# Two front stages of a transformer chain become one, with the context kept on chip

**Profiler page.** One profiled execution on the slowest core, in us unless ns is written; L12 is line 12 of the kernel. 1 busy time (PEld: TensorE's weight loads), 2 busy tenths in 40 slices (PEclk: granted clock), 3 DMA queues, 4 the chain that ended last, 5 costly groups with the idle time before them and its releaser, 6 DMA issues.

```text
span 1101.6 us, 17658 instructions; the slowest of 8 cores (1093.5 to 1101.6 us)
## 1 busy us (share of the span) xinstructions
PE 853.0 (77%) x6354; PEld 466.3 (42%) x6354; DVE 778.6 (71%) x1242; ACT 657.2 (60%) x1252; POOL 137.0 (12%) x369
## 2 busy tenths in 40 slices
PE   5553987483577777686767878978899999999997
PEld 5432675251333232333423333444455555555553
DVE  5643522347998789898789999647587687788770
ACT  0232312160275858585555887966587787788786
POOL 0011006220311211212101001011100000100000
PEclk9966989575598889998788999989999999999998
DMA  4397930512213131314020212133143224232200
GB/s 109 109 168 169 228 71 4 151 52 75 58 27 76 42 79 35 86 54 98 20 85 2 62 40 56 30 76 89 32 102 79 57 46 97 47 73 62 59 2 5
DMA packets 75384, 77.45 MB, mean 70 GB/s; under 512 B 10259, under 2 KB 66899, under 8 KB 73171
## 3 DMA queue, kind: packets, MB, share of 16 engines
q1 hardware_dynamic: 75298, 76.33, 29.0%
HBM read 52.33 MB, written 23.86 MB: 69 GB/s over the span
## 4 chain that ended last, share of the span: by engine, by line
PE 41%; ACT 14%; DVE 10%; issue 7%; DMA 7%; SPq 2%; POOL 1%; ACTq 0%; DVEq 0%; POOLq 0%
PE net_psum L1107 14%; PE net_psum L1061 9%; PE net_psum L1080 9%; ACT net_probs L1233 9%; ACT net_below L1220 3%; DMA k_cross<-net_side_parts 3%; PE net_psum L1088 2%; DVE net_rest L1325 2%; DVE net_top_a L1321 2%; DVE net_partial L1335 2%; DVE net_top_b L1341 1%; DVE net_stat_s L1335 1%; DMA net_side_in<-ctx_normed 1%; DMA net_side_in<-ctx_turned 1%; PE net_psum L1182 1%
## 5 line engine op out<-in xcount | busy, mean ns | idle before, releaser
L1233 ACT ACTIVATE net_probs<-net_psum,net_exp_bias_plain 128x512 f32<-128x512 f32 (+1 forms) x464 | 282.7, 690 | 56.0 <-PE net_psum L1080 55.4
L1335 DVE TENSOR_REDUCE net_partial<-net_psum 128x1 f32<-128x512 f32 (+1 forms) x416 | 251.8, 662 | 66.0 <-PE net_psum L1061 65.8
L1080 PE MATMUL net_psum<-qs_cross,ks_cross 128*128 128x256 bf16 (+1 forms) x1248 | 229.6, 279 | 35.9 <-ACT net_probs L1233 21.5
L1061 PE MATMUL net_psum<-ks_cross,qs_cross 128*128 128x512 bf16 (+1 forms) x768 | 218.6, 354 | 46.2 <-DVE net_rest L1325 32.6
L1107 PE MATMUL net_psum<-net_probs,net_values_x 128*32 128x256 f32 (+1 forms) x2496 | 171.5, 389 | 17.3 <-ACT net_probs L1233 15.3
L1080 PEld LDWEIGHTS net_psum<-qs_cross,ks_cross 128*128 128x128 bf16 (+1 forms) x1248 | 107.0, 100 | 145.1 <-ACT net_probs L1233 69.4
L1233 ACT ACTIVATE net_probs<-net_psum,net_exp_bias_topk 128x512 f32<-128x512 f32 (+1 forms) x208 | 133.5, 685 | 41.6 <-PE net_psum L1088 40.4
L1321 DVE MAX8 net_top_a<-net_psum 128x8 f32<-128x1601 f32 x64 | 116.7, 1823 | 21.2 <-PE net_psum L1061 21.0
L1220 ACT ACTIVATE net_below<-net_psum 128x512 bf16<-128x512 f32 (+1 forms) x208 | 115.4, 599 | 15.2 <-PE net_psum L1080 14.9
L1341 DVE MAX8 net_top_b<-net_rest 128x8 f32<-128x1601 f32 x64 | 116.9, 1827 | 1.8
L1325 DVE MATCH_REPLACE8 net_rest<-net_top_a,net_psum 128x1601 f32<-128x1601 f32 x64 | 116.3, 1817 | 0.6 <-issue 0.6
(11 more groups left out here) (260 smaller groups left out, 920.9 us busy)
## 6 DMA issues: line engine op xcount, KB each, us to landing
ks_cross<-k_cross SPq DMA_DIRECT2D x72, 300.2 KB
net_values_x<-v_cross SPq DMA_DIRECT2D x12, 432.0 KB, 3.5
k_cross<-net_side_parts SPq DMA_DIRECT2D x24, 192.0 KB
qs_cross<-q_parts SPq DMA_DIRECT2D x24, 150.0 KB, 6.8
v_cross<-net_side_rows SPq DMA_DIRECT2D x24, 144.0 KB
q_parts<-w_mod_sb SPq DMA_DIRECT2D x15, 192.0 KB, 2.2
q_parts<-w_first_sb SPq DMA_DIRECT2D x15, 192.0 KB
k_cross<-ctx_parts SPq DMA_DIRECT2D x6, 384.0 KB, 7.3
```

The costliest lines, as they stand in the source:

```text
L1061: last = pe.matmul(out[:, at:at + c1 - c0], qs[l][g][0:ROWS_ALL, h, qt * 128:qt * 128 + 128], ks[l][g][0:ROWS_ALL, h, c0:c1], start=True, ...
L1080: last = pe.matmul(bank("st", l, n, u)[0:p, i * width:(i + 1) * width], ks[l][g][0:ROWS_ALL, h, c * 128:c * 128 + p], qs[l][g][0:ROWS_ALL, ...
L1233: act.activation(probs[0:p, slot["probs", l, n, c][0], q0:q0 + BANK], bank("st", l, n, u)[0:p, :], ACT.Exp, bias=exp_bias["topk" if kind = ...
L1335: dve.tensor_reduce(out, psum[:, first_bank, 0:k * width].rearrange("p (k n) -> p k n", k=k), AX.X, ALU.max, negate=True).then_inc(s_free[ ...
```

**Old kernel.**

- time, median of 3 runs: 1110.54 us (1106.56 to 1141.88)
- the profiled execution's own time: 1103.41 us
- its span, slowest core: 1101.6 us (all cores 1093.5 to 1101.6)
- PE busy: 853.0 us, 77% of the span
- VectorE (DVE) busy: 778.6 us, 71%
- ScalarE (ACT) busy: 657.2 us, 60%
- GpSimd (POOL) busy: 137.0 us, 12%
- read, written in memory: 52.33 MB, 23.86 MB
- mean granted TensorE clock of this core: 0.889

**Reference program.**

```python
# L0: an attention whose keys are the context itself, then experts
q = nx @ Wq; k = context @ Wk; v = context @ Wv
evidence = softmax(q k^T / sqrt(128)) @ v
# L1: modulation m = silu(cond) @ w_ada + b_ada gives scales, shifts and gates
x = x + self_attention(ln(x) * (1 + sc) + sh) * g
x = x + top16_cross_attention(..., context @ w_kv + b_kv) * g
x = x + swiglu(...) * g
# L2: the same frame, plain softmax over context @ kv_w + kv_b
# L3: x + cross attention of x with ada_ln(context, cond), both modulated
```

**Change tried.**

`modulation` and `prepare` give way to one stage, `front`. The context is loaded into tiles that stay through `evidence`, and these loads are issued in the first block of code. The turned context stays on chip as well; it is still stored, since a later stage reads it. `evidence` uses both tiles and loads neither. The gates are made by one product of 512 columns and one of 128 for each batch element, and their bias is added by VectorE, from rows broadcast to all partitions, where the kernel before used a product for each gate and one for each bias. The inverse deviation is made by GpSimd with a power. The normalised context is turned after all keys and values are made. The spare rows of the key tiles are zeroed as f32 words, half as many elements. The loads of x and of the weights for the experts are issued within `front`.

```diff
-def modulation(nc, tag, cond_sb, silu_t, w, bias, gate_bias, ones_row, columns, plus_one, of_silu, gates, weights_ready, zero_spare):
...
-def prepare(nc, tag, X, items, columns, eps, raw_outs, norm_outs, norm_cols, w, bias_col, bias_rows, ident, weights_ready,
...
+def front(nc, tag, items, raw, raw_loaded, turned, turned_dram, normed_dram, k_dram, v_dram, norm_cols, cond_sb, silu_t, w, bias,
+          gate_rows, w_kv, k_bias, v_bias, ident, columns, plus_one, of_silu, gates, zero_spare, ready, load_ahead):
...
             @block.sync
             def _(sp):
+                for u, (b, r0, rows) in enumerate(items):
+                    p, nt = min(128, rows), len(tiles_of[u])
+                    sp.wait_ge(turn_copied, u + 1)
+                    sp.dma_start(turned_dram[b, :, r0:r0 + rows], turned[b][:, r0:r0 + rows]).then_inc(raw_stored, 16)
+                    sp.wait_ge(v_added, u + 1)
+                    sp.dma_start(v_dram[b, r0:r0 + rows, :].rearrange("(c p) n -> p c n", p=p),
+                                 v_out[u % 2][0:p, 0:nt * VW].rearrange("p (c n) -> p c n", n=VW)).then_inc(v_stored[u % 2], 16)
+                    sp.wait_ge(low_ready, u + 1)
+                    sp.dma_start(k_dram[b].rearrange("(i d) h n -> (d h) i n", i=PARTS)[:, :, r0:r0 + rows],
+                                 parts[u % 2][:, :, 0:rows]).then_inc(k_stored[u % 2], 16)
+                    if u == 2:
+                        load_ahead(sp)
+                for u, (b, r0, rows) in enumerate(items):
+                    sp.wait_ge(turn_copied, NI + u + 1)
+                    sp.dma_start(normed_dram[b, :, r0:r0 + rows], norm_turned[u % 2][:, 0:rows]).then_inc(norm_stored[u % 2], 16)
...
             @block.gpsimd
             def _(pool):
+                for i in range(2):
+                    pool.memset(v_out[i][:, :].rearrange("p (n r) -> p n r", r=D + 1)[:, :, D:D + 1], 1.0).then_inc(ones_set, 1)
...
+                for u, (_, _, rows) in enumerate(items):
+                    p, nt = min(128, rows), len(tiles_of[u])
+                    pool.wait_ge(stats_ready, before[u + 1])
+                    pool.tensor_scalar(spread[0:p, u, 0:nt], mean_var[0:p, u, 0:nt, 1], 1e-5, 1.0, ALU.add, ALU.mult
+                                       ).then_inc(spread_ready, 1)
+                    pool.wait_ge(spread_ready, u + 1)
+                    pool.tensor_tensor(inverse[0:p, u, 0:nt], spread[0:p, u, 0:nt], power[0:p, 0:nt], ALU.pow
+                                       ).then_inc(root_ready, 1)
+                    pool.wait_ge(middle_ready, u + 1)
+                    pool.tensor_tensor(parts[u % 2][:, 2, 0:rows], remains[u % 2][:, 0:rows], parts[u % 2][:, 1, 0:rows],
+                                       ALU.subtract).then_inc(low_ready, 1)
             @block.tensor
             def _(pe):
...
+                def project(u):
+                    b, r0, rows = items[u]
+                    pe.wait_ge(turn_copied, u + 1)
+                    if u == 0:
+                        pe.wait_ge(*ready["w_kv"])
+                    if u >= 2:
+                        pe.wait_ge(k_taken, 2 * (u - 1))
+                    pe.matmul(k_ps[u % 2][:, 0:rows], w_kv[:, 0, :], turned[b][:, r0:r0 + rows], start=True, stop=True
+                              ).then_inc(k_made, 1)
+                    if u >= 2:
+                        pe.wait_ge(v_added, u - 1)
+                    for c0, p in tiles_of[u]:
+                        last = pe.matmul(v_ps[u % 2][0:p, c0:c0 + C], turned[b][:, r0 + c0:r0 + c0 + p], w_kv[:, 1, :],
+                                         start=True, stop=True)
+                    last.then_inc(v_made, 1)
...
+                def make_gates():
+                    pe.wait_ge(k_taken, 2 * NI)
+                    pe.wait_ge(v_added, NI)
+                    for b in range(B):
+                        condition = silu_t[:, b:b + 1].broadcast_to([128, 128])
+                        pe.matmul(k_ps[b][:, :], condition, w[:, n:n + WIDE, :].rearrange("p k c -> p (k c)"), start=True, stop=True)
+                        for k in range(WIDE, n_gates):
+                            at = ((k - WIDE) * B + b) * C
+                            last = pe.matmul(v_ps[0][:, at:at + C], condition, w[:, n + k, :], start=True, stop=True)
+                    last.then_inc(gates_made, 1)
+                for u in range(AHEAD):
+                    turn_raw(u)
+                for u in range(NI):
+                    project(u)
+                    if u + AHEAD < NI:
+                        turn_raw(u + AHEAD)
+                modulate()
+                for u in range(NI):
+                    turn_norm(u)
+                    if u == 3:
+                        make_gates()
             @block.scalar
             def _(act):
...
+                copy_raw(0)
+                copy_raw(1)
+                for u in range(NI):
+                    if u + 2 < NI:
+                        copy_raw(u + 2)
+                    take_keys(u)
+                for u in range(NI):
+                    copy_norm(u)
             @block.vector
             def _(dve):
+                def statistics(u):
+                    p, nt = min(128, items[u][2]), len(tiles_of[u])
+                    dve.wait_ge(raw_loaded[u], 16)
                     for i in range(nt):
+                        dve.bn_stats(stats[0:p, u, i, :], raw[u][0:p, i, :]).then_inc(stats_part, 1)
                     for i in range(nt):
...
+                def add_v_bias(u):
+                    p, nt = min(128, items[u][2]), len(tiles_of[u])
+                    dve.wait_ge(v_made, u + 1)
+                    if u == 0:
+                        dve.wait_ge(ones_set, 2)
+                        dve.wait_ge(*ready["v_bias"])
+                    if u >= 2:
+                        dve.wait_ge(v_stored[u % 2], 16 * (u // 2))
+                    out = v_out[u % 2][0:p, 0:nt * VW].rearrange("p (c h r) -> p c h r", h=H, r=D + 1)[:, :, :, 0:D]
+                    made = v_ps[u % 2][0:p, 0:nt * C].rearrange("p (c h d) -> p c h d", h=H, d=D)
...
+                def remain(u):
+                    rows = items[u][2]
+                    dve.wait_ge(k_taken, 2 * u + 2)
+                    if u >= 2:
+                        dve.wait_ge(low_ready, u - 1)
+                    dve.tensor_tensor(remains[u % 2][:, 0:rows], value[u % 2][:, 0:rows], parts[u % 2][:, 0, 0:rows], ALU.subtract
+                                      ).then_inc(remain_ready, 1)
+                    dve.wait_ge(remain_ready, u + 1)
+                    dve.tensor_copy(parts[u % 2][:, 1, 0:rows], remains[u % 2][:, 0:rows]).then_inc(middle_ready, 1)
+                def normalise(u):
+                    p, nt = min(128, items[u][2]), len(tiles_of[u])
+                    dve.wait_ge(root_ready, u + 1)
+                    dve.wait_ge(stats_ready, before[u + 1])
+                    if u >= 2:
+                        dve.wait_ge(turn_made, NI + u - 1)
                     for i in range(nt):
+                        dve.tensor_scalar(normed[u % 2][0:p, i, :], raw[u][0:p, i, :], mean_var[0:p, u, i, 0:1],
+                                          inverse[0:p, u, i:i + 1], ALU.subtract, ALU.mult).then_inc(normed_ready, 1)
...
+                def add_to_gates():
+                    dve.wait_ge(gates_made, 1)
+                    dve.wait_ge(*ready["gate_rows"])
+                    for b in range(B):
+                        dve.tensor_tensor(gates[:, 0:WIDE, b * C:b * C + C], k_ps[b][:, :].rearrange("p (k c) -> p k c", c=C),
+                                          gate_rows[:, 0:WIDE, :], ALU.add).then_inc(gates_added, 1)
+                        for k in range(WIDE, n_gates):
+                            at = ((k - WIDE) * B + b) * C
+                            dve.tensor_tensor(gates[:, k, b * C:b * C + C], v_ps[0][:, at:at + C], gate_rows[:, k, :], ALU.add
+                                              ).then_inc(gates_added, 1)
+                zero_spare(dve)
+                for u in range(NI):
+                    statistics(u)
+                    add_v_bias(u)
+                    remain(u)
+                normalise(0)
+                normalise(1)
+                add_to_columns()
+                for u in range(2, NI):
+                    normalise(u)
+                    if u == 4:
+                        add_to_gates()
...
-                for b in range(B):
-                    sp.dma_start(turned[b][:, :], ctx_turned[b]).then_inc(turned_loaded[b], 16)
-                    sp.dma_start(rows[b][:, 0:FULL, :], ctx[b, 0:FULL * 128, :].rearrange("(c p) n -> p c n", p=128)
-                                 ).then_inc(rows_loaded[b], 16)
-                    sp.dma_start(rows[b][0:size[-1], FULL, :], ctx[b, FULL * 128:LC, :]).then_inc(rows_loaded[b], 16)
...
-                        last = pe.matmul(mix_ps[:, 0:T], rows[b][0:size[c], c, :], w_turned[0:size[c], c, :],
```

(129 more changed lines are left out.)

369 lines of the change are left out of this document (118 added, 251 removed).

**Predicted.** Transfers were taken to bound the merged stage: 10.6 MB after some 20 us, about 58 us at 182 GB/s, ending near 76 us instead of 103.5. So 1110 less 28 to 29 gave 1081 us, range 1064 to 1098.

**Effect.** Change in run time: -1.5%.

The changed kernel takes 1093.57 us (median of 4 runs, 1091.81 to 1095.65) against 1108.55 us for the kernel before on the same chip. The ratio is 0.9851, with a 95% interval of 0.982 to 0.9882: by this ratio some 16 us are gained. The profiled execution took 1095.65 us, and its slowest core spans 1093.8 us. (The median of the kernel before includes one slow execution of 1141.88 us, which the ratios leave out; its other three have a median of 1106.56 us, so by plain times the gain is 13 us.)

The account below looks back on a forecast made before the run.

Parts of the forecast that it names:

- The first stage ends with VectorE's zeroing, near 39 us: Kernel before, first of two serial stages: VectorE's zeroing, from 10.77 us to 38.36, ends last there.
- Zeroing half the elements takes some 3 us per tile: Front, spare rows of the key tiles: some 3 us for each of four tiles, estimated from the 5.39 us row.
- Values and keys start near 24 us: Merged stage: context loads hide under the halved zeroing, so values and keys can start near 24 us.
- From 20 us on the queues are full, so 10.6 MB at 182 GB/s take 58 us and the stage ends near 76: Merged stage: 10.6 MB remain after some 20 us, taking about 58 us at mean 182 GB/s; end near 76 us.
- ScalarE's wait of 11.2 us for the stores of the turned context goes: Second stage before: ScalarE waits 11.2 us for stores of the turned context; the change was to remove this wait.
- The cheap gate products lie off the path: Merged stage: the cheaper gate products lie off the path; no time was given for them.
- The evidence stage gains nothing from its missing loads: Evidence stage: losing 3.3 MB of loads counts as nothing, since engines and not loads should end it.
- The rival: a serial tail behind the modulation's products, stage end near 95, 1102 us: Merged stage's end: VectorE's order and last normalised stores make a serial tail; about 1102 us, within 2%, chance 0.29.

**Why the prediction was right in direction and twice too large.**

The forecast was 1081 us from 1110, a gain of some 28 us, range 1064 to 1098. Measured were 1093.57 us and a gain of 16 us by the ratio 0.9851 (13 us by the plain times). The time lies in the upper part of the range, and the gain of 1.5% is the outcome "within 2%", which had a chance of 0.29 against 0.68 for more.

**The main cause of the gain** is that VectorE zeroes spare rows of the key tiles in half the time. With that alone put back (the key tiles in their old shape, rows of 5.39 us), the otherwise fully changed kernel took 1104.22 us against 1104.73 for the kernel before, ratio 0.9994 (0.9964 to 1.0024): the whole gain was gone. The evidence stage then started at 101.0 us, median over the cores, and not at 89.0. The kernel before, given only the short zeroing and the cheap gate products (one of 512 and one of 128 columns for each batch element), reached a ratio of 0.987 without any merging.

Point by point:

- *The first stage ends with VectorE's zeroing, near 39 us.* Right: the median over the cores is 38.8.
- *Zeroing half the elements takes some 3 us per tile.* Right: 2.73 us. That is 0.852 ns an element in f32 and, at 5.39 us for 6404, 0.842 ns in bf16, so the cost goes by elements and not by bytes. The Trainium skill, page "VectorE: DVE Perf Modes", section "Zero memsets can be issued as uint32 (trn2)", says that a memset takes one cycle per element whatever the type, and that zeros can go as 32 bit words where the pattern is a whole number of words. The traces agree, 5.39 against 2.73 us.
- *Values and keys start near 24 us.* Off by 5 us: the zeroing ends at 28.8 on the slowest core. The context's loads lengthen the first block of code, which every engine has to wait out, and the stage starts at 13.2 us against 10.1.
- *From 20 us on the queues are full, so 10.6 MB at 182 GB/s take 58 us and the stage ends near 76.* **This is the step that failed.** The rate was right: from 30 to 70 us the changed kernel moved 158, 119, 281 and 178 GB/s, 184 on average. But the queues were not full. From 20 to 30 us they moved 62 GB/s, because no value leaves before VectorE is done zeroing and the stores behind it are issued in order, and from 70 to 90 us 97 and 112 GB/s. So evidence started at 91.0 us on the slowest core, 15 us after the forecast. By an estimate from these rates, at 182 GB/s the bytes of the first stretch would have needed 3.4 us of its 10 and those of the last 11.5 of its 20, so the two lose some 15 us. The sum was also short by itself: 20 and 58 are 78, not 76, and values and keys, which it let start near 24 us, were counted from 20. The zeroing was taken as something under which the transfers hide, when it was the gate in front of them: behind it the stage takes 60.7 us, and the second stage before took 63.6 from the same point. Loading the context early and keeping it on chip shortened this by 2.9 us only; the 3.3 MB that the evidence stage no longer loads had been loaded behind this point.
- *ScalarE's wait of 11.2 us for the stores of the turned context goes.* It went, since turned items are no longer overwritten, but its place was taken. Two key buffers remain, and the keys of item 5 were written 14.1 us after the key store of item 3 was issued, behind the loads of the next stage. With these loads issued before all stores it was 4.4 us.
- *The cheap gate products lie off the path.* In the merged stage no run isolates them, but they are not plainly off it: they are made in the tail, and the waits there show `DVE gates L303 <- PE front_v L190: 3.3, 1, 3.3`, so VectorE waits 3.3 us for them before it normalises the last three items. With the stages apart they matter: before, the last gate product ended at 35.3 us, so short zeroing alone could have won about 3 us of that first stage, while with wide products TensorE was done at 25.0, just ahead of VectorE's 25.3. That they were needed there is argued from these rows; no run had the one without the other.
- *The evidence stage gains nothing from its missing loads.* Right, and it even took 1.3 us more, for a table load of 1.28 us that the front no longer does.
- *The rival: a serial tail behind the modulation's products, stage end near 95, 1102 us.* There is such a tail: the last key store is issued at 70.3 us and evidence starts at 91.0. But two other orders did not give it back. With the modulation's products moved into idle time the ratio stayed at 0.9852, and with the normalised context interleaved it was 0.9893. Both left the gate products behind the last keys, so a third order is open. What did help was to issue the next stage's loads while VectorE zeroes: ratio 0.9792, evidence 5.2 us sooner.
- *TensorE's clock*, which the prediction does not mention. On the slowest core the granted clock of the 10 us stretches was 0.50 to 0.82 from 20 to 90 us, and before it was 1.00 up to 60 us. The modulation's first 28 products took 5.97 us here at a granted 0.50 and 6.11 us before at 1.00, so these rows show no loss. Moved into TensorE's idle time they took 3.19 us, again at 1.00, so the granted clock alone does not tell their time, and no run isolates what it costs the stage.

Of the 16 us, 13.3 lie ahead of the evidence stage and 1.3 are given back in it. From the experts' last write to the end the cores take a median of 908 us against 911 before, with single cores from 904 to 917. This part was not changed, and a repeat of the changed kernel on another chip took 913 us in it, so these 3 us are not clear of the spread between executions and chips.

**What to carry to other kernels.**

Before two stages are overlapped, ask what the first result of the second one still waits for: here one engine's zeroing stood ahead of nearly all stores. Shortened together with the gate products, and with no merge, it gave a ratio of 0.987 against 0.985 for the whole change, and the merge without it gave nothing. A count of bytes over a rate is a bound for the end only if the queues are full all along; look up when the first store can be issued and what keeps the last ones apart. Loads that nobody needs yet belong in the stretch where the queues stand empty, not just ahead of stores that double buffers wait for. And when one engine issues all stores in order, a store that waits holds back those behind it that are ready.

**What the runs showed of the hardware that was not expected.**

- A memset of zeros over a bf16 tile was carried out as 32 bit words when the tile was flat (64x3202 uint32, 2.73 us), and as bf16 when the same bytes had the shape 4 x 1601 (64x6404 bf16, 5.39 us). The gap behind each also differs: 0.62 against 1.28 us. The query tiles, 4 x 256, ran as words in every kernel (64x512 uint32), so two dimensions alone do not prevent it; that the odd row of 1601 elements does is argued, not shown.
- Stores of 256 KB of one shape landed after 2.3 us in a half empty stretch and after 9.6 us in a full one; the same normalised store took 4.9 us once it was spread among the others.
- A key store of 48.8 KB was held 14.1 us when 1.6 MB of weights had been issued 4 us ahead of it, and at most 4.4 us without them.
- A full stretch is not a fast one: between 40 and 50 us the DMA share was 1.19 at 119 GB/s, with value and key stores in flight, and in the next 10 us 1.08 at 281 GB/s, with the weights' load in it.
